# Making the back product's weights with one ScalarE and one VectorE pass per step, and turning x3 on TensorE

**Profile.** How to read it: one execution, slowest core, us unless ns; L and a number is a source line. 1 busy time by engine, 2 the same in 40 slices (tenths; PEclk the granted TensorE clock), 3 DMA queues, 4 the chain that set the end, 5 groups by cost and what they waited for, 6 DMA issues and landing times.

```text
span 711.8 us, 13213 instructions
## 1 busy us (share of the span) xinstructions
PE 642.6 (90%) x4094; PEld 419.6 (59%) x4094; DVE 583.5 (82%) x1017; ACT 348.4 (49%) x772; POOL 170.2 (24%) x153
## 2 busy tenths in 40 slices
PE   8999999979798989898979897979798988999886
PEld 8999999655555555555554545555454454545432
DVE  5621212889898989898989898989899998989896
ACT  6411213446464645564656565555546464747370
POOL 4000011323232223232213131323222222223220
PEclk9999999999999999999999999999999999999998
DMA  9310146969797878788887888887878786889470
GB/s 334 119 47 29 60 148 223 364 233 308 231 294 248 285 258 278 269 284 263 277 269 267 278 263 264 276 259 257 277 243 266 251 289 237 288 263 343 151 246 30
DMA packets 89520, 170.25 MB, mean 239 GB/s; under 512 B 9762, under 2 KB 14754, under 8 KB 89506
## 3 DMA queue, kind: packets, MB, share of 16 engines
q1 hardware_dynamic: 89218, 169.69, 72.0%
q10 hardware_dynamic: 288, 0.40, 0.2%
HBM read 161.67 MB, written 8.39 MB: 239 GB/s over the span
## 4 chain that ended last, share of the span: by engine, by line
DVE 51%; PE 32%; issue 12%; ACT 3%; DMA 1%; DVEq 1%; POOL 0%; SPq 0%; POOLq 0%
DVE w_left L611 21%; DVE w_right L611 17%; PE d L901 7%; PE r L791 7%; PE c L791 5%; PE c L871 4%; PE d L791 2%; DVE yt L517 2%; ACT w_right L445 2%; DVE low L651 1%; PE c L885 1%; DMA out_x<-out_sb 1%; DVE x3b L632 1%; DVE out_sb L705 1%; DVE pv_lo L517 1%
## 5 line engine op out<-in xcount | busy, mean ns | idle before, releaser
L611 DVE SCALAR_TENSOR_TENSOR w_right<-w_right,coeff_sb,q_raw 128x512 f32<-128x512 f32 x256 | 204.7, 851 | 27.7 <-ACT w_right L445 27.3
L611 DVE SCALAR_TENSOR_TENSOR w_left<-w_left,coeff_sb,q_raw 128x512 f32<-128x512 f32 x256 | 215.5, 905 | 0.1
L461 ACT ACTIVATE x3t<-x3b 32x128 f32<-32x128 f32 x496 | 152.7, 308 | 62.1 <-DVE x3b L632 39.1
L871 PE MATMUL c<-pv_hi,yt 128*128 128x448 f32 (+1 forms) x512 | 173.8, 395 | 0.0
L358 POOL TENSOR_SCALAR w_left<-mask_left 128x1024 f32<-128x1024 int32 x64 | 77.2, 1206 | 327.5 <-DMA mask_left<-in_mask 327.5
L871 PEld LDWEIGHTS c<-pv_hi,yt 128*128 128x128 f32 x512 | 97.9, 191 | 38.5 <-issue 24.3
L901 PE MATMUL d<-w_left,x3t 128*64 128x512 f32 x512 | 117.5, 599 | 3.2 <-DVE w_left L611 3.2
L901 PE MATMUL d<-w_right,x3t 128*64 128x512 f32 (+1 forms) x512 | 116.7, 594 | 3.5 <-DVE w_right L611 3.5
L358 POOL TENSOR_SCALAR w_right<-mask_right 128x1024 f32<-128x1024 int32 x64 | 79.8, 1248 | 156.1 <-DMA mask_right<-in_mask 156.1
L871 PE MATMUL c<-pv_lo,yt 128*128 128x512 f32 (+1 forms) x256 | 97.7, 382 | 0.0
L901 PEld LDWEIGHTS d<-w_right,x3t 128*64 128x64 f32 x512 | 33.7, 138 | 70.2 <-issue 58.2
(11 more groups left out here) (110 smaller groups left out, 700.2 us busy)
## 6 DMA issues: line engine op xcount, KB each, us to landing
mask_left<-in_mask SPq DMA_DIRECT2D x128, 512.0 KB, 6.3
mask_right<-in_mask SPq DMA_DIRECT2D x128, 512.0 KB, 6.3
x_in<-in_x SPq DMA_DIRECT2D x16, 512.0 KB, 3.4
out_x<-out_sb SPq DMA_DIRECT2D x31, 256.0 KB, 5.6
a_raw<-in_labelers SPq DMA_DIRECT2D x32, 128.0 KB, 2.3
q_raw<-in_w3t SPq DMA_DIRECT2D x8, 512.0 KB, 5.3
m_raw<-in_m2ext SPq DMA_DIRECT2D x7, 580.0 KB, 9.3
m_raw<-in_w SPq DMA_DIRECT2D x6, 512.0 KB, 3.2
```

What stands on the lines that cost most here:

```text
L461: ins = nc.scalar.activation(dst, src, ACT.Copy)
L611: ins = nc.vector.scalar_tensor_tensor(out=slot(s, False)[:, b, :], in0=slot(s, False)[:, b, :], scalar=coeff_sb[:, bass.ds(2 * q + b, 1)] ...
L871: ins = mm(c_ps[h][:, 0:n_cols], yt[:, k, a, :], b[:, k, cols], start=(k == 0 and n == 0), stop=False)
```

**Timings so far.**

- time, median of 3 runs: 715.45 us (713.73 to 719.34)
- the profiled execution, its own time: 713.64 us
- its span: 711.8 us
- busy: TensorE, VectorE, ScalarE, GpSimd: 642.6 (90%), 583.5 (82%), 348.4 (49%), 170.2 us (24%)
- from 300 to 400 us: TensorE, VectorE, ScalarE, GpSimd: 91.17, 94.55, 57.72, 27.76 us
- DMA share and rate from 300 to 400 us: 0.83, 270 GB/s
- from 680 to 700 us: TensorE, VectorE: 13.85, 19.88 us
- chain that ended last, by engine: VectorE 51%, TensorE 32%, issue 12%
- the 496 small moves of x3 on ScalarE: 152.7 us, 308 ns each
- ScalarE copy of 128x512 out of PSUM to `yt`: 595 ns each
- VectorE turns of x3, 128x512 and 128x448: 704 and 635 ns each

**Computes.**

```python
x = x + L0(x)   # x @ W.T + a low-rank product chosen by a label
x = x + L1(x)   # einsum('bct,bcd->bdt', x, W[condition])
x = x + L2(x)   # x @ W.T + top-2 of 8 gated low-rank experts
# last layer, per block b
sign = 2 * mask - 1                        # mask: int32 0/1, (32, 1024, 1024)
x = x + (x @ W.T + bias + (x @ sign[b]) * coeff[b])
```

**Modification.** ScalarE now makes the signs of all 16 steps and multiplies them by the block's coefficient at once: two passes of 128x512 per step, one for each block, with scale 2c and bias -c read from two small tables. VectorE adds q in one pass of 128x1024 per step. GpSimd has no work after the setup. The merges are eight steps ahead of TensorE in place of four. ScalarE copies x3 out of PSUM, TensorE turns it in four 128x128 transposes per half into a PSUM bank that was unused (`turn_ps`), and ScalarE copies the four turned blocks in one pass to `x3t`. The order of work on ScalarE, VectorE and TensorE is changed to suit.

```diff
-                nc.gpsimd.tensor_scalar(slot(s, False), slot(s), 2.0, -1.0, ALU.mult, ALU.add).then_inc(sign_even, 1)
...
 # ScalarE
-                act.wait_ge(mask_ok[s], 16 * (q + 1))
-                nc.scalar.activation(slot(s, False), slot(s), ACT.Copy, scale=2.0, bias=-1.0).then_inc(sign_odd, 1)
+                act.wait_ge(mask_ok[s], 16 * (q + 1)).then_inc(mask_seen, 1)
+                for b in range(2):
+                    ins = nc.scalar.activation(slot(s, False)[:, b, :], slot(s)[:, b, :], ACT.Identity,
+                                               scale=twice_c[:, bass.ds(2 * q + b, 1)],
+                                               bias=minus_c[:, bass.ds(2 * q + b, 1)])
+                ins.then_inc(sign_ok, 1)
...
-            def x3_move(t, h, columns=(0, 1, 2, 3)):
-                act.wait_ge(x3b_ok, 2 * t + h + 1)
-                for i in range(4):
-                    for j in columns:
-                        dst, src = quadrant(h, i, j)
-                        ins = nc.scalar.activation(dst, src, ACT.Copy)
-                ins.then_inc(moved_act, 1)
+            def x3_copy(t, h):
+                act.wait_ge(x3_done, 2 * t + h + 1)
...
+                if h == 0:
+                    hi(x3b[:, :], c_ps[0][:, :]).then_inc(x3b_ok, 1)
+                else:
+                    hi(x3b[:, 0:HALF - PX], c_ps[1][:, 0:HALF - PX])
+                    hi(x3b[:, HALF - PX:HALF], r0[:, 0:PX]).then_inc(x3b_ok, 1)
+
+            def x3_move(t, h):
+                act.wait_ge(turned, 2 * t + h + 1)
...
+                hi(x3t[:, 4 * h:4 * h + 4, :, :], turn_ps[:, :].rearrange("p (k b n) -> p k b n", k=KT // 2, b=2))\
+                    .then_inc(moved, 1)
...
             def iteration(t, prefetch):
                 q = t - 1
+                x3_move(q, 1)
                 y_hi(t, 0, r2)
                 y_hi(t, 1, r1)
-                to_sign(q, 7)
-                x3_move(q, 1)
+                for s in range(8, 14):
+                    to_sign(q, s)
                 low_hi(t)
-                to_sign(q, 9)
-                to_sign(q, 11)
+                to_sign(q, 14)
+                to_sign(q, 15)
                 exponent(t)
-                to_sign(q, 13)
+                for s in range(3):
+                    to_sign(t, s)
                 if prefetch:
                     a_hi(t + 1)
                 gt_upper(t)
-                to_sign(q, 15)
-                to_sign(t, 1)
                 to_sign(t, 3)
-                act.wait_ge(slice_used, STEPS * q + KT + KT // 2)
+                x3_copy(t, 0)
+                for s in range(4, 7):
+                    to_sign(t, s)
                 x3_move(t, 0)
-                to_sign(t, 5)
+                to_sign(t, 7)
+                x3_copy(t, 1)
...
 # VectorE, merge
-                for b in range(2):
-                    ins = nc.vector.scalar_tensor_tensor(
-                        out=slot(s, False)[:, b, :], in0=slot(s, False)[:, b, :],
-                        scalar=coeff_sb[:, bass.ds(2 * q + b, 1)],
-                        in1=q_raw[:, k, HALF * h:HALF * h + HALF], op0=ALU.mult, op1=ALU.add)
-                ins.then_inc(w_dve, 1)
+                wide = q_raw[:, k, HALF * h:HALF * h + HALF].unsqueeze(1).to_broadcast([P, 2, HALF])
+                nc.vector.tensor_tensor(slot(s, False), slot(s, False), wide, ALU.add).then_inc(w_ok, 1)
...
 # VectorE, iteration
-                merge(q, 4)
+                merge(q, 8)
                 y_lo(t, 0, r2)
                 y_lo(t, 1, r1)
-                merge(q, 5)
-                merge(q, 6)
-                merge(q, 7)
-                merge(q, 8)
+                for s in range(9, 13):
+                    merge(q, s)
                 pick_low(t)
-                merge(q, 9)
+                merge(q, 13)
                 low_lower(t)
-                merge(q, 10)
-                merge(q, 11)
+                merge(q, 14)
                 route_top(t)
                 route_gates(t)
-                merge(q, 12)
+                merge(q, 15)
+                for s in range(2):
+                    merge(t, s)
+                gt_lower(t)
                 finish(q, 0)
-                gt_lower(t)
...
-                merge(q, 13)
-                merge(q, 14)
-                x3_turn(t, 0)
-                merge(q, 15)
-                for s in range(4):
+                for s in range(2, 8):
                     merge(t, s)
-                x3_turn(t, 1)
                 finish(q, 1)
...
 # TensorE
+            def x3_turn(t, h):
+                pe.wait_ge(x3b_ok, 2 * t + h + 1)
+                if h == 1 or not (isinstance(t, int) and t == 0):
+                    pe.wait_ge(moved, 2 * t + h)
+                for k in range(KT // 2):
+                    ins = nc.tensor.transpose(turn_ps[:, P * k:P * k + P], x3b[:, P * k:P * k + P], ident[:, :])
+                ins.then_inc(turned, 1)
...
-            front += [("back", 1), ("x3", 1, 1), ("gated",), ("x3", 1, 2), ("x3", 1, 3), ("tail", 0), ("back", 2)]
+            front += [("back", 1), ("x3", 1, 1), ("gated",), ("x3", 1, 2), ("x3", 1, 3), ("tail", 0), ("back", 2), ("turn",)]
...
             def iteration(t):
+                x3_turn(t - 1, 1)
                 y_parts(t)
```

More of the change, by code:

```diff
@@ L53, in layers_kernel @@
     NV = 264
-    BLK = 32
     V0 = NPV - NV
@@ L126, in layers_kernel @@
     coeff_sb, _ = at("coeff_sb", [P, NB], F32)
+    twice_c, _ = at("twice_c", [P, NB], F32)
+    minus_c, _ = at("minus_c", [P, NB], F32)
     lang_hot, _ = at("lang_hot", [P, PAIRS, E], BF16)
@@ L153, in layers_kernel @@
         back_ps = [bank("d0"), bank("d1")]
+        turn_ps = bank("turn_ps")
         last_ps = [back_ps[1], c_ps[1]]
@@ L185, in layers_kernel @@
         x3_done, x3b_ok = sem("x3_done"), sem("x3b_ok")
-        moved_act, moved_dve = sem("moved_act"), sem("moved_dve")
+        turned, moved = sem("turned"), sem("moved")
         mask_ok = [sem(f"mask_ok{s}") for s in range(STEPS)]
         mask_seen = sem("mask_seen")
-        sign_even, sign_odd = sem("sign_even"), sem("sign_odd")
-        w_dve, slice_used = sem("w_dve"), sem("slice_used")
+        sign_ok, w_ok, slice_used = sem("sign_ok"), sem("w_ok"), sem("slice_used")
         bias_in, out_ok, stored = sem("bias_in"), sem("out_ok"), sem("stored")
@@ L210, in y_cols @@
             return slice(TOK * b, TOK * b + TOK)
[L212 to L216, removed]
         def slot(s, whole=True):
@@ L228, in pair_a @@
             return tile[:, :, NEXT:NPV].rearrange("p k (b r) -> p b k r", b=2)
+        TABLES = 3 + 2 * E
         block = ctx.enter_context(nc.Block())
@@ L353, in _ @@
                 pool_diag(m2_raw[:, k, P * k:P * k + P]).then_inc(m2_diag, 1)
-            def to_sign(q, s):
-                pool.wait_ge(mask_ok[s], 16 * (q + 1)).then_inc(mask_seen, 1)
-                nc.gpsimd.tensor_scalar(slot(s, False), slot(s), 2.0, -1.0, ALU.mult, ALU.add).then_inc(sign_even, 1)
[L360 to L368, removed]
             for k in range(KT):
@@ L371, in _ @@
                 pool_diag(q_raw[:, k, P * k:P * k + P]).then_inc(q_diag, 1)
-            with pool.Fori(0, PAIRS - 1) as q:
-                signs(q, True)
-            signs(PAIRS - 1, False)
         @block.scalar
@@ L442, in to_sign @@
             def to_sign(q, s):
-                act.wait_ge(mask_ok[s], 16 * (q + 1))
-                nc.scalar.activation(slot(s, False), slot(s), ACT.Copy, scale=2.0, bias=-1.0).then_inc(sign_odd, 1)
+                act.wait_ge(mask_ok[s], 16 * (q + 1)).then_inc(mask_seen, 1)
[4 more added lines that the diff above has]
+                ins.then_inc(sign_ok, 1)
+            act.wait_ge(tables_ok, TABLES)
+            to_sign(0, 0)
             to_sign(0, 1)
-            to_sign(0, 3)
             y_hi(0, 0, r2)
@@ L454, in _ @@
                 hi(bs[:, cuts[c]:cuts[c + 1]], set_ps[0][c][:, 0:w]).then_inc(p_hi_ok, 1)
-            def x3_move(t, h, columns=(0, 1, 2, 3)):
-                act.wait_ge(x3b_ok, 2 * t + h + 1)
-                for i in range(4):
-                    for j in columns:
-                        dst, src = quadrant(h, i, j)
-                        ins = nc.scalar.activation(dst, src, ACT.Copy)
-                ins.then_inc(moved_act, 1)
+            def x3_copy(t, h):
+                act.wait_ge(x3_done, 2 * t + h + 1)
+                if h == 1 or not (isinstance(t, int) and t == 0):
+                    act.wait_ge(turned, 2 * t + h)
+                if h == 0:
[5 more added lines that the diff above has]
+                act.wait_ge(turned, 2 * t + h + 1)
+                if not (isinstance(t, int) and t == 0):
+                    act.wait_ge(slice_used, STEPS * (t - 1) + KT + KT // 2 * (h + 1))
+                hi(x3t[:, 4 * h:4 * h + 4, :, :], turn_ps[:, :].rearrange("p (k b n) -> p k b n", k=KT // 2, b=2))\
+                    .then_inc(moved, 1)
             def low_hi(t):
@@ L489, in iteration @@
                 gt_upper(t)
```

(60 more changed lines are left out.)

**Predicted.** VectorE together with TensorE was taken to bound the 36.16 us pair. A pair of 33.9 us, 2.3 less, saves 34 us over 15 pairs and the end 7: 715.45 - 34 - 7 is about 674 us, range 658 to 693.

**Effect.** Run time went down by 5.1%.

The changed kernel took 680.31 us in the median of 4 runs (679.24 to 682.54), the kernel before 717.39 us (713.73 to 719.67) in 4 runs: a ratio of 0.9492, 95% interval 0.9438 to 0.9546. The profiled execution took 679.24 us, with a span of 677.4 us against 711.8 us.

A forecast was written before the change was run, and what follows sets the result against it.

The forecast's parts named there:

- VectorE bounds it, and late small answers cost TensorE 3.8 us per pair: In a pair of 36.16 us, VectorE bounds together with TensorE, which waits 3.8 us for late small VectorE work.
- The passes fall from 27 to 16 us, so the answers come in time: VectorE per pair: 32 passes of 851 ns become 16 of about 1.02 us; late answers nearly vanish.
- ScalarE, at about 25 us per pair, is off the path: ScalarE per pair: 19 us of half passes, 5.5 of other work, 10 of small moves dropped; not limiting.
- 0.3 us of waits left per pair: TensorE's waits remaining in each pair after the change, within a forecast pair of 33.9 us.
- VectorE falls to about 24 us per pair: VectorE's load per pair after lighter passes and without 1.5 us of turns: about 24 us.
- A ScalarE half pass takes about 0.6 us: ScalarE's sign making: 32 half passes per pair, each near the 595 ns of its 512-column copy, 19 us.
- A merge takes about 1.02 us: VectorE's single pass per step, scaled from 1149 ns for 1160 columns; 16 per pair, 16 us.
- Eight transposes, 1.2 us per pair: TensorE's added work for turning x3: eight transposes at 0.15 us in a row, together 1.2 us.
- The end gains 7 us: At the kernel's end the last 12 merges no longer hold TensorE back, saving another 7 us.
- The other side: ScalarE's half pass costs 1054 ns, pair 39.2 us, kernel about 755 us; slower by over 1% given 0.04.

The follow-up runs named there:

- turn alone: Kernel before with only the turn of x3 moved to TensorE and ScalarE copies; merges still four steps ahead, weights made as before: 693.46 us, ratio 0.9717.
- order alone: Kernel before in the new order, eight steps ahead, with its old turn and weights (odd signs as two half passes): 707.66 us, ratio 0.9897.

**Why the prediction was right in its number and wrong in where the gain came from.**

The forecast was 674 us, from 658 to 693; 680.3 us was measured. The main cause is the turn of x3 on TensorE together with the order eight steps ahead, not the lighter making of the weights. The kernel before with only these two (weights still made with GpSimd's signs and two VectorE passes per step) took 680.99 us, 0.957 of the kernel before; the whole change took 0.949, and the intervals overlap. Stage by stage, from the profiled executions (us; "first group" is the start of the first back group, "VectorE" its busy time per pair):

| kernel | first group at | per pair | VectorE | end | span |
|---|---|---|---|---|---|
| before | 138.17 | 36.33 | 33.8 | 28.7 | 711.8 |
| turn alone | 139.03 | 35.02 | 32.5 | 27.0 | 691.4 |
| order alone | 141.22 | 35.92 | 33.5 | 25.0 | 705.0 |
| order and turn | 141.68 | 34.39 | 31.9 | 19.6 | 677.1 |
| the change (with new weights, no GpSimd) | 143.43 | 34.26 | 25.2 | 20.1 | 677.4 |
| the change, GpSimd's even signs kept, their coefficient left out | 142.18 | 33.24 | 29.3 | 18.7 | 659.4 |

- **"VectorE bounds it, and late small answers cost TensorE 3.8 us per pair": right.** In the kernel before TensorE waited 41.9 us for them in 400 us, in the changed kernel 17.5. In the first four kernels of the table VectorE is busy for 93% of a pair's time, and a pair becomes shorter as VectorE's work does.
- **"The passes fall from 27 to 16 us, so the answers come in time": the passes became lighter, but that is not where the time came from.** With order and turn alone, and all 32 passes kept, TensorE's waits had already fallen to 14 us in 400. Moving the turn alone (it takes 1.5 us per pair off VectorE, just ahead of the answer for y, and 10 us of small moves off ScalarE) brought 20 us; the order eight ahead brought 12 us more on top by the medians of the runs, 14 by these spans, 7 of them in the last pair. The 1.5 us of turns were in the forecast; the order and the small moves were not counted as helping TensorE. Which of its two savings makes the turn's 20 us no run separates; VectorE's own work fell by 1.4 us per pair and the pair by 1.3.
- **"ScalarE, at about 25 us per pair, is off the path": the step that failed.** ScalarE was busy for 27.4 us per pair, and its signs came late. VectorE stood idle for them for 60 of 400 us, and the 1.46 us that TensorE still waited in each pair came from that. This took back what the lighter passes bring: with GpSimd still making the even signs (their coefficient left out), one VectorE pass per step instead of two took the kernel from 681.0 to 660.4 us and TensorE's waits from 14 to 3 us in 400; giving all signs to ScalarE took it back to 680.3 us. (With all signs on ScalarE, going from two passes to one was worth 10 us, 690.5 to 680.3, although ScalarE's half passes became longer by it.) With y_lo moved ahead of the first waiting merge, the wait came back 1.2 us long at the next small answer and the kernel took 678.2 us. ScalarE was not full: it stood still for 3.61 us at the start of a pair, waiting for TensorE's transposes with those signs next in its program. Whether signs placed ahead of that wait would win the time back is open.
- **"0.3 us of waits left per pair": mis-sized, 1.46 us.** TensorE's other work was 32.8 us per pair, where the forecast had 33.6 with the transposes; why it was lower stays open. The two errors are opposite, so a pair took 34.26 us instead of 33.9: part of the hit is luck.
- **"VectorE falls to about 24 us per pair": 25.2 us.** The forecast's own terms (94.55% of 36.16 us, less 11 us of passes and 1.5 of turns) give 21.7.
- **"A ScalarE half pass takes about 0.6 us": 0.804 us.** The 595 ns row had immediate operands; with immediates this pass took about as long, 618 ns, and 804 ns with scale and bias from tables. The Trainium skill, in "ScalarE: Activation LUTs", section "What ACT_TABLE_LOAD costs", gives 186 ns + 0.833 ns per element and about 93 ns for each pointer operand; an estimate by that page is 612 ns for a pass of 512 with immediates and 798 ns with both tables, and the trace agrees within 6 ns.
- **"A merge takes about 1.02 us": 1.221 us.** The 1149 ns it was scaled from are the mean of six shapes up to 1160 wide, not the duration of the widest; with the shapes kept apart, the trace of the kernel before has 1450 ns for 1160 columns and 1226 ns for 1024. The Trainium skill, in "VectorE: DVE Perf Modes", section "The TRN2 errata — SBUF-src ops pay a fixed extra latency per instruction", gives (N + 151) / 0.96 ns for a 32-bit add of two tensors; for 1024 an estimate by that page is 1224 ns, and the trace agrees.
- **"Eight transposes, 1.2 us per pair": right.** The chain has 2 x 0.59 us. Made twice, they cost 0.87 us more per pair and the kernel took 696.3 us.
- **"The end gains 7 us": 8.7 us.** The 5.3 us lost at the start were not in the sum; the order alone lost 3.1 us there, the turn alone 0.9.
- **The other side, 39.2 us per pair if a half pass cost 1054 ns,** was aimed at the right engine. With the turn put back on VectorE and ScalarE a pair took 40.9 us and the kernel 785.2 us: in this order ScalarE can make all the signs only because the change took 10 us of small moves per pair off it.

No run made the weights in the new way with the old order and the old turn, so what they would bring there is not known.

**What to carry to other kernels.**

Where a full engine gives small answers to the bottleneck, ask for each of them what stands ahead of it in program order and what that in turn waits for; moving the turn away from there brought 20 us here, while the new division of the weights' work, added to the new order and turn, brought nothing on top. When work is moved to an idle engine, cost it there as a chain of hand-overs and not as a share of busy time: ScalarE, 70% busy, paced VectorE and through it TensorE, and it stood idle for 3.61 us just before the signs that came late. Try the parts of a bundle one by one: with GpSimd's half of the signs kept, their coefficient left out, the kernel was 20 us faster. That shows where the time is; a kernel that also multiplies those signs was not built.

**What the runs showed of the hardware.**

GpSimd stretches VectorE's passes. The multiply-add of 128x512 took 744 ns in the mean with GpSimd idle; with GpSimd's passes beside it 919 ns for the left half of the columns and 865 for the right, and single ones up to 1618. The tensor add of 128x1024 went from 1221 to 1595 and 1332 ns. The Trainium skill, in "GPSIMD Engine Reference", section "8. Key points", says that GpSimd shares its SBUF interfaces with VectorE and contends with VectorE instructions that have two SBUF inputs; both of these have two, and the traces agree. Yet here the stretched passes were the cheaper side: with GpSimd making half of the signs (their coefficient left out) the kernel was 20 us faster.

With the turn back on VectorE and ScalarE, TensorE stood idle for 6.35 us in each pair. After that its granted clock was 0.60 in the mean over the next 7.1 us, mostly at 1.2 GHz, and nine x3 matmuls took 3.84 us in place of 2.10; over the 13.6 us after that it was 1.00 again; the other kernels, with waits of up to 1.9 us in their pairs, had a granted clock of 0.988 to 1.00 over their profiled executions.
